# Two-head score products in the row halves of the matrix array, six part products instead of nine

### Which function is being tuned?

```python
h = modulate(ln(x), shift, scale)
qkv = (h @ w_qkv + b_qkv)                       # 16 heads of 9 channels, 512 rows, batch 2
scores = einsum('bhnd,bhmd->bhnm', q, k) * 9 ** -0.5
attn = softmax(scores, axis=-1)
x = x + gate * (einsum('bhnm,bhmd->bhnd', attn, v) @ w_proj + b_proj)
...                                             # experts (block 0) or MLP (block 1)
```

### What does the change do?

Only the six part products with i + j < 3 are kept, so a head has 54 rows (56 with the maximum). Even heads lie on partitions 0 to 63 and odd heads on 64 to 127 of `Qs` and `Ks`, eight pairs deep; a unit of maxima takes tiles of both heads of a pair, and in a slot each maximum product of one half stands next to a score product of the other. The weights' columns, `qk_parts` and the writes follow that layout: 7 part writes for a batch instead of 4. A piece of `Qs` and `Ks` is loaded by 6 key DMAs and 12 query DMAs (9 rows each) instead of 3 and 3, in 2 pieces instead of 3 or 4; of batch 0 GpSimd issues the query loads, and ScalarE six of them at the start. GpSimd does this at the start ahead of its split of the parts of batch 1. Each pair of maxima takes two writes.

```diff
 PARTS = 3
-PAIRS = PARTS * PARTS * HD
-MROW = PAIRS
+TERMS = tuple((i, j) for i in range(PARTS) for j in range(PARTS - i))
+MROW = len(TERMS) * HD
 MPARTS = 2
+HALF = P // 2
+NP = NH // 2
 SROWS = MROW + MPARTS
...
 LATE_FROM = 8
-PIECES = (((0, G), (G, 2 * G), (2 * G, NH)), tuple((h, h + G) for h in range(0, NH, G)))
-PIECES_AT = (((0, 1), (0, 3), (1, 1), (1, 3)), ((1, 3), (2, 0), (2, 2), (3, 0)))
+QK_WRITES = 4 + PARTS
+LOADS = 2 * (PARTS + len(TERMS))
+POOL_LOADS = {(0, 0): len(TERMS), (0, 1): 2 * len(TERMS), (B, 0): 2 * len(TERMS), (B, 1): 2 * len(TERMS)}
+PIECES = (((0, 2), (2, NP)), ((0, NP // 2), (NP // 2, NP)))
+PIECES_AT = (((0, 3), (1, 3)), ((2, 0), (3, 0)))
 def pieces_after(stage):
...
     return u if u is not None and u < B * NH else None
-def tiles_of(stage):
-    return stage[3:5] if stage[0] == "max" and len(stage) > 3 else (0, NT)
+def tile_of(u, k4):
+    return k4 % 2, 2 * (u % 2) + k4 // 2
 def turns_pair(stage):
-    if stage[0] not in ("max", "slot") or tiles_of(stage)[1] < NT:
+    if stage[0] not in ("max", "slot"):
         return None
...
 def m_landed(pair):
-    return (pair % 4, 16 * (pair // 4 + 1)) if 2 * pair < NH else (pair % 4, 16 * ((pair - NH // 2) // 4 + 1))
+    return pair % 4, 32 * ((pair if pair < NP else pair - NP) // 4 + 1)
 def finishes(stage):
...
-        qk_dram = nc.dram_tensor("qk_parts", (B * L, 2, PARTS, HD * NH, N), BF16, kind="Internal").ap()
+        qk_dram = nc.dram_tensor("qk_parts", (B * L, 2, 2, PARTS * HD, NP, N), BF16, kind="Internal").ap()
         mod_dram = nc.dram_tensor("modulation", (L, 3, B, 2, C), F32, kind="Internal").ap()
...
         stored = sem("stored")
+        def load_keys(queue, n, piece):
+            lo, hi = PIECES[n % B][piece]
+            for q in range(2):
+                for i in range(PARTS):
+                    r = HALF * q + HD * TERMS.index((i, 0))
+                    queue.dma_start(Ks[n % B][r:r + HD * (PARTS - i), lo:hi, :],
+                                    qk_dram[n, 1, q, 0:HD * (PARTS - i), lo:hi, :]).then_inc(qk_in[n][piece], 16)
+        def load_queries(queue, n, piece, done, parities=(0, 1)):
+            lo, hi = PIECES[n % B][piece]
+            for q in parities:
+                for i, j in TERMS:
+                    r = HALF * q + HD * TERMS.index((i, j))
+                    queue.dma_start(Qs[n % B][r:r + HD, lo:hi, :],
+                                    qk_dram[n, 0, q, HD * i:HD * (i + 1), lo:hi, :]).then_inc(done, 16)
         block = ctx.enter_context(nc.Block())
...
                     n = B * l + b
-                    parts = qk_dram[n]
-                    main = (HD - 1) * NH
-                    for c, w, r, rows, lo in ((0, 0, 0, main, 0), (1, 1, 0, main, 0),
-                                              (2, 0, 0, NH, main), (2, 1, NH, NH, main)):
-                        if not first <= c < last:
-                            continue
+                    for c in range(first, min(last, 3)):
                         if n == 1:
                             sp.wait_ge(qk_pool, c + 1)
                         else:
                             sp.wait_ge(qk_split, 3 * max(n - 1, 0) + c + 1)
-                        sp.dma_start(parts[w, :, lo:lo + rows, :].rearrange("i r n -> r i n"),
-                                     qkp[n][r:r + rows, c, :, :]).then_inc(qk_out[n], 16)
+                        if c < 2:
+                            for q in range(2):
+                                sp.dma_start(qk_dram[n, c, q].rearrange("(i d) h n -> (d h) i n", i=PARTS)[0:HALF],
+                                             qkp[n][HALF * q:HALF * (q + 1), c, :, :]).then_inc(qk_out[n], 16)
+                        else:
+                            for i_ in range(PARTS):
+                                sp.dma_start(qk_dram[n, :, :, HD * i_ + HD - 1].rearrange("w q h n -> (w q) h n"),
+                                             qkp[n][0:2 * NH, 2, i_, :]).then_inc(qk_out[n], 16)
                 for n, piece in pieces_after(stage):
-                    b, parts = n % B, qk_dram[n]
-                    sp.wait_ge(qk_out[n], 4 * 16)
+                    sp.wait_ge(qk_out[n], QK_WRITES * 16)
                     if n >= B:
                         sp.wait_ge(t_full, scores_ended(n - B))
-                    lo, hi = PIECES[b][piece]
-                    cols, done = slice(lo * N, hi * N), qk_in[n][piece]
-                    src = parts[1].rearrange("j (d h) n -> d j (h n)", h=NH)[:, :, cols]
-                    for i_ in range(PARTS):
-                        r = HD * PARTS * i_
-                        sp.dma_start(Ks[b][r:r + HD * PARTS, lo:hi, :], src).then_inc(done, 16)
-                    src = parts[0].rearrange("i (d h) n -> (i d) (h n)", h=NH)[:, cols]
-                    for j in range(PARTS):
-                        sp.dma_start(Qs[b][j:PAIRS:PARTS, lo:hi, :], src).then_inc(done, 16)
+                    load_keys(sp, n, piece)
+                    if n % B:
+                        load_queries(sp, n, piece, qk_in[n][piece])
                 if stage[0] == "ada" and stage[1:] != (0, 0):
                     _, l, part = stage
                     sp.wait_ge(t_free, T_AT[i + 1])
                     sp.dma_start(mod_dram[l, part], mod_row[l, part]).then_inc(mod_out, 16)
                 if stage == ("max", 0, UNIT_LEAD - 1):
+                    sp.wait_ge(ones_in, 32)
+                    for q in range(2):
+                        sp.dma_start(Ks[1][HALF * q + MROW:HALF * q + SROWS, :, :],
+                                     onesb[:, :].unsqueeze(1).to_broadcast([MPARTS, NP, N])).then_inc(ones_in, 16)
                     sp.wait_ge(mod_out, 16 * (3 * L - 1))
...
                     sp.wait_ge(t_free, T_AT[i + 1])
-                    sp.dma_start(Qs[n % B][MROW:SROWS, h:h + 2, :], mT[:, pair % 2, :]).then_inc(m_in[pair % 4], 16)
+                    for q in range(2):
+                        sp.dma_start(Qs[n % B][HALF * q + MROW:HALF * q + SROWS, h // 2, :],
+                                     mT[MPARTS * NT * q:MPARTS * NT * (q + 1), pair % 2, :]).then_inc(m_in[pair % 4], 16)
         @block.gpsimd
...
             pool.wait_ge(w_split, 1)
-            pool.wait_ge(nat_ready, 2)
             link(G_.memset(Va[1][:, :, :, :], 0.0))
             G_.memset(Va[1][:, :, :, HD:HD + 1], 1.0).then_inc(v_ready[1], 1)
+            pool.wait_ge(qk_out[0], QK_WRITES * 16)
+            load_queries(pool, 0, 0, q_pool[0][0], (0,))
+            load_queries(pool, 0, 1, q_pool[0][1])
+            pool.wait_ge(nat_ready, 2)
             load_raw("proj0")
...
             for i, stage in enumerate(SCHED):
+                for n, piece in pieces_after(stage):
+                    if n == B:
+                        pool.wait_ge(qk_out[n], QK_WRITES * 16)
+                        pool.wait_ge(t_full, scores_ended(n - B))
+                        load_queries(pool, n, piece, q_pool[n // B][piece])
                 pair = turns_pair(stage)
...
             act.wait_ge(ones_ready, 1)
-            for b in range(B):
-                act.dma_start(Ks[b][MROW:SROWS, :, :],
-                              onesb.unsqueeze(1).to_broadcast([MPARTS, NH, N])).then_inc(ones_in, 16)
+            for q in range(2):
+                act.dma_start(Ks[0][HALF * q + MROW:HALF * q + SROWS, :, :],
+                              onesb[:, :].unsqueeze(1).to_broadcast([MPARTS, NP, N])).then_inc(ones_in, 16)
             for i, stage in enumerate(SCHED):
...
                         heads_first(wstk[:, 0:3 * C], wqk_stk[0][:, :])
+                    if stage == ("turn", 0, 1, "a") and i < WHERE[("max", 0, 0)]:
+                        act.wait_ge(qk_out[0], QK_WRITES * 16)
+                        load_queries(act, 0, 0, qk_in[0][0], (1,))
                 elif kind == "qkv":
                     _, l, b, first, last = stage
                     n = B * l + b
-                    if n == 0:
-                        act.wait_ge(ones_in, 16 * B)
                     if n > 1 and first == 0:
-                        act.wait_ge(qk_out[n - 1], 4 * 16)
+                        act.wait_ge(qk_out[n - 1], QK_WRITES * 16)
                     if n == B:
...
                     if g == 0 and k == 0:
-                        act.wait_ge(qk_out[n0], 4 * 16)
+                        act.wait_ge(qk_out[n0], QK_WRITES * 16)
                     for j in range(G):
                         bank = take(t_at + j)
                         if done >= 2 and j == 0:
                             act.wait_ge(p_used, done - 1)
-                        A.activation(probs[:, k % 2, j, :], bank[:, :], ACT.Exp, scale=SCALE).then_inc(t_free, 1)
+                        A.activation(probs[:, k % 2, j ^ 1, :], bank[:, :], ACT.Exp, scale=SCALE).then_inc(t_free, 1)
                 pair = turns_pair(stage)
...
                 u = unit_of(stage)
-                first, last = tiles_of(stage)
                 for k4 in range(NT):
```

(88 more changed lines are left out.)

### What did one profiled run look like?

One profiled execution on the slowest core, in us unless ns is written; L12 is line 12 of the kernel. 1 busy time (PEld: TensorE's weight loads), 2 busy tenths in 40 slices (PEclk: granted clock), 3 DMA queues, 4 the chain that ended last, 5 costly groups with the idle time before them and its releaser, 6 DMA issues.

```text
span 420.0 us, 6271 instructions
## 1 busy us (share of the span) xinstructions
PE 387.5 (92%) x2087; PEld 175.9 (42%) x2087; DVE 295.4 (70%) x835; ACT 220.8 (53%) x441; POOL 99.8 (24%) x182
## 2 busy tenths in 40 slices
PE   8799979999989997999999988789999999988996
PEld 5445312333234232585846635413333333222555
DVE  7964957998987934464499176795988888951743
ACT  1443146787847786505354231335777777687330
POOL 4429995864736200000000001000001010000000
PEclk9999968999989999999999999956999999999999
DMA  7035964459100000000001350000234100000001
GB/s 183 15 106 157 226 110 125 118 147 308 37 2 2 3 0 2 0 2 1 2 0 63 100 167 11 1 0 0 77 88 147 34 2 0 3 0 2 0 2 56
DMA packets 19839, 24.15 MB, mean 58 GB/s; under 512 B 5438, under 2 KB 16083, under 8 KB 19483
## 3 DMA queue, kind: packets, MB, share of 16 engines
q1 hardware_dynamic: 14538, 21.37, 17.0%
q0 software_dynamic: 3808, 1.73, 2.7%
q10 hardware_dynamic: 1460, 0.66, 0.6%
HBM read 19.38 MB, written 4.14 MB: 56 GB/s over the span
## 4 chain that ended last, share of the span: by engine, by line
PE 69%; DVE 19%; ACT 4%; DMA 3%; issue 3%; SPq 1%; DVEq 0%; ACTq 0%
PE bank L1210 13%; PE bank L1376 11%; PE bank L1352 10%; PE bank L1393 9%; PE bank L1336 8%; DVE nmax L997 7%; PE bank L1362 3%; ACT prob L1160 3%; PE bank L1411 2%; PE bank L1339 2%; DMA Qs<-mT 2%; PE bank L1269 2%; PE bank L1303 1%; PE bank L1240 1%; DVE hN L748 1%
## 5 line engine op out<-in xcount | busy, mean ns | idle before, releaser
L997 DVE TENSOR_REDUCE nmax<-bank 128x1 f32<-128x512 f32 x256 | 165.5, 684 | 40.4 <-PE bank L1376 39.6
L1160 ACT ACTIVATE prob<-bank 128x512 f32<-128x512 f32 x256 | 135.5, 602 | 55.4 <-PE bank L1393 48.7
L1376 PE MATMUL bank<-Ks,Qs 81*128 81x512 bf16 x256 | 100.8, 399 | 10.7 <-DVE nmax L997 8.9
L1393 PE MATMUL bank<-Qs,Ks 83*128 83x512 bf16 x256 | 98.7, 398 | 8.8 <-ACT prob L1160 3.8
L1210 PE MATMUL bank<-prob,Va 128*32 128x512 f32 x512 | 72.4, 639 | 0.2
L624 POOL DMA_DIRECT2D Qs<-mT x24 | 13.9, 581 | 242.9 <-ACT mT L1167 208.6
L1376 PEld LDWEIGHTS bank<-Ks,Qs 81*128 81x128 bf16 x256 | 25.6, 100 | 77.6 <-DVE nmax L997 46.7
L1145 ACT ACTIVATE big<-bank 128x512 f32<-128x512 f32 (+1 forms) x46 | 27.5, 597 | 56.9 <-PE bank L1339 56.7
L1352 PE MATMUL bank<-w,big 128*128 128x144 f32 (+1 forms) x320 | 43.8, 303 | 0.4 <-DVE nmax L997 0.4
L1393 PEld LDWEIGHTS bank<-Qs,Ks 83*128 83x128 bf16 x256 | 25.3, 101 | 40.3 <-ACT prob L1160 15.4
L1352 PEld LDWEIGHTS bank<-w,big 128*128 128x128 f32 (+1 forms) x320 | 37.5, 189 | 5.8 <-DVE nmax L997 1.0
(11 more groups left out here) (174 smaller groups left out, 440.9 us busy)
## 6 DMA issues: line engine op xcount, KB each, us to landing
Ks<-qk_parts SPq DMA_DIRECT2D x36, 108.0 KB
Qs<-qk_parts SPq DMA_DIRECT2D x36, 108.0 KB
qk_parts<-prob SPq DMA_DIRECT2D x4, 384.0 KB, 2.6
mod<-modulation SPq DMA_DIRECT2D x5, 288.0 KB, 5.0
Ks<-qk_parts SPq DMA_DIRECT2D x6, 216.0 KB
Qs<-qk_parts SPq DMA_DIRECT2D x6, 216.0 KB
w<-in_L_cond_w_dram SPq DMA_DIRECT2D x3, 432.0 KB, 5.4
w<-in_L_cond_w_dram SPq DMA_DIRECT2D x4, 288.0 KB, 3.3
```

Source lines behind the costliest of these rows:

```text
L997: V.tensor_reduce(nmax[:, half, odd * NT + k:odd * NT + k + 1], bank[:, :], AX.X, ALU.max, negate=True).then_inc(s_free, 1)
L1160: A.activation(probs[:, k % 2, j, :], bank[:, :], ACT.Exp, scale=SCALE).then_inc(t_free, 1)
L1376: M.matmul(bank[:, :], Qs[b][0:MROW, h_, k4 * P:(k4 + 1) * P], Ks[b][0:MROW, h_, :], start=True, stop=True).then_inc(s_full, 1)
L1393: M.matmul(bank[:, :], Ks[b][0:SROWS, h0 + k4, k * P:(k + 1) * P], Qs[b][0:SROWS, h0 + k4, :], start=True, stop=True).then_inc(t_full, 1)
```

### How long did it take before?

| | before |
|---|---|
| median time, us | 425.62 |
| profiled execution, span, us | 420.0 |
| PE busy | 387.5 us (92%) |
| DVE busy | 295.4 us (70%) |
| ACT busy | 220.8 us (53%) |
| POOL busy | 99.8 us (24%) |
| chain that ended last | PE 69%, DVE 19%, ACT 4%, DMA 3%, issue 3% |

### Faster or slower?

The edit cost 2.7% of the run time.

The changed kernel takes 438.39 us, the median of 4 runs (434.8 to 441.67), against 424.98 us before (4 runs): a ratio of 1.0272, 95% interval 1.0201 to 1.0343. It is slower by about 11.5 us by the ratio, 13.4 by the medians. A ratio leaves out the runs that lie more than 1.5% above the fastest of their kernel, a median counts them all. The execution in its profile took 441.67 us, the longest of its runs; what follows rests on waits that the other kernels with the same DMAs repeat, and on timed runs.

The account below looks back on a forecast made before the run. The prediction took VectorE's row maxima, not TensorE, as close to the bound in the slots. From 425.6 us, a gain of 14 and a loss of 10 gave 421.6, stated as 421 us, range 409 to 434.

Parts of the forecast that it names:

- The bound: Slots with maxima: VectorE is close to the bound; removing all its waits there gives at most 18.3 us.
- The gain: 14 us: about 10 from VectorE's waits in slots with maxima, some 4 from slots without and block 1's early maxima.
- the price of GpSimd's loads: Start of block 0: GpSimd issues query loads before splitting batch 1's parts, so the first slot comes some 3 us later.
- the strongest way to the other side: 0.7 us per small load: batch 1 9 us late, first slot 6, block 0's maxima 7; about 433 us; slower by over 1%: 0.33.
- The issue price: Batch 1 in block 1, first piece: 6 + 12 issues on one queue at 0.7 us, 12.6 instead of 4.5.
- The term for batch 1 in block 1: More, smaller key and query loads ahead of batch 1's first product in block 1 cost about 5 us.
- The 2 us for block 0's later maxima: In block 0 the longer load queues hold up writes of maxima, a loss of about 2 us.

### Why was the prediction wrong?

The main cause of the measured outcome: the change issues the query loads of batch 0 from GpSimd at the start of both blocks, where they hold up what stands behind them. Without these loads, and with GpSimd's memset of V back in its old place, the same change takes 418.3 us, 0.982 of the kernel before, where with them it takes 438.4 us, 1.027. The difference is 4.6%, about 19 us. With only block 0's share of the loads moved to SyncE, and nothing else changed, the ratio is already 1.003.

- **The bound was right.** The prediction said that VectorE's row maxima bound the slots and that at most its waits could go. Between the same points eight slots went from 24.4 to 22.3 us, with VectorE busy 21.9 of them. The prediction took half to two thirds of the waits as the gain; in these undisturbed slots four fifths of them went (1.9 us of waits became 0.4).
- **The gain was near its size, but the changed kernel kept little of it.** The prediction forecast 14 us (10 in the slots with maxima, 4 elsewhere). With the overlap of the two halves alone undone, on the kernel without loads on GpSimd, the time rises from 418.3 to 428.9 us: the overlap is worth 10.6 us (by the ratios 2.9%, 12 us; their intervals leave some 6 to 18). Six products instead of nine without the overlap came out no faster than the kernel before, at 1.010 of it with the added DMAs; 54 rows take a row-half, which is what lets two run at once. In the changed kernel's own profile, block 0's slots took 109.2 us, 108.6 before, at a granted clock of 0.84 instead of 0.94; without GpSimd's loads they took 103.3 us at 0.93. These are single executions, and what lowered the clock in them is not shown.
- **The step that failed is the price of GpSimd's loads.** The prediction named the mechanism at the start of block 0 (GpSimd issues loads ahead of its split, SyncE waits for the split ahead of writing the maxima) and priced it at 3 us, 6 in the strongest way to the other side. In the profile the first score product came 11.9 us later; with the loads alone moved to SyncE it comes 9.4 us of that earlier. Putting GpSimd's start back as it was, the memset too, takes the ratio from 1.027 to 1.001, about 11 us; moving the loads alone takes it to 1.003. The prediction counted the shift only partly: 18 loads at 0.5 us are 9 us of GpSimd, and the weight loads and three splits that SyncE waits for all stand behind them. The split began at 48.4 us instead of 35.3. The first maxima were ready at 51.2 us; SyncE issued their write at 60.4.
- **The rest of the late start has another source.** GpSimd began its loads at 34.5 us because the parts that they read were written 5 us late (27.2 us instead of 22.2), before GpSimd had issued any of them. The memset of V, moved ahead beside VectorE's work, is the likely one: in three kernels with it there the write came at 26.3 to 27.2 us, in four with it in its old place at 22.7 to 24.9. What this costs in the whole is not settled: 3.9 us by the medians, 0.2% by the ratios.
- **A whole term was missing.** For block 1's batch 0, whose 24 loads GpSimd issues too, the prediction had no price and gave no reason. GpSimd needed 11.9 us for them, and the first maxima waited 4.45 us. Moving them to SyncE as well took the time from 425.4 to 418.3 us, 7 us, more than the wait itself. The profiles agree: from the end of block 0's slots to block 1's first score product it is 112.4 us in the change, 105.5 without these loads, 104.4 before. TensorE's granted clock shows part of the rest: over the 39 us from the wait to block 1's first slots it was 0.83 with block 1's loads alone on GpSimd, and 0.97 over the 34 us without them.
- **The issue price was wrong the other way.** The prediction's sum reckoned with 0.7 us for a small load, from the 27-row loads before, and allowed only that 9-row loads are "somewhat faster". They measured 0.36 us on SyncE (twelve in 4.27) and 0.5 on GpSimd (18 in 8.98). SyncE could carry all of them: with 42 more issues on its queue the kernel was faster than the one before. The Trainium skill, DMA: Bandwidth & Descriptors, section SWDGE vs HWDGE vs iDMA, says that GpSimd's descriptors are written by software and those of SyncE and ScalarE by hardware, which sets up faster; the 0.5 and 0.36 us agree. (At the prediction's own 0.7 us batch 1 would come 8.1 us late, 12.6 less 4.5; its strongest way says 9.)
- **The term for batch 1 in block 1 was of the right kind, and somewhat high.** It was priced at 5 us; TensorE waited 3.65 us there in the change, 0.70 before, so some 3 us more. Without GpSimd's loads it waits as long (3.96), which that kernel still has to gain. The 2 us for block 0's later maxima were not measured apart.
- **The lower clock came with the loads and not with the overlap.** The changed kernel's mean clock was 0.911 to 0.935 in its runs, before 0.948 to 0.971. Moving the loads, with the memset, brought it to 0.943 to 0.965, and undoing the overlap did not raise it. Behind a wait products run at 1.2 GHz instead of 2.4: eight records of the product with V right behind the late first slot took 1.93 us, and 1.07 later. The kernel before has the same there (1.94), so that stretch is no new loss; the lower clock lies in the slots that follow in block 0 and in block 1's first maxima. How much of the 19 us is wait and how much half clock was not separated.

### What carries over to other kernels?

Before giving DMAs to another engine's queue, read what already stands behind them in that engine's program, and who waits for that: here a split began 13 us late, 9 of them the issue of 18 loads of half a microsecond, and through an in-order queue the first slot came late with it. Price an issue from rows of the same shape and queue, not from the nearest load. Where two engines are close to a bound, read the gain of speeding one as the other's idle time between the same two points, and check the whole stage beside the undisturbed stretch.

### What did the runs show of the hardware?

- A product over the whole array between two half-array products costs far more than its columns. With 256 fillers of 256 columns the kernel took 83 us more, 0.32 us each, where 256 columns pass in about 0.11 us at full clock (half the 0.22 us between products of 512 columns). Part of it is the lost overlap, and part the half clock through block 0's slots. The Trainium skill, TensorEngine Tiling (Array Packing), section Key Properties, says that a change of tiling mode drains TensorE. With the same fillers and no loads on GpSimd it is 0.75 us from filler to filler at full clock, where the three products need about 0.55 us one after the other: that agrees, but the rows do not show the drain apart from other waits.
- In that kernel TensorE was granted half its clock through the larger part of block 0's slots (0.50 from 60 to 173 us) while it was busy nine tenths of the time or more; in block 1's slots, with the same instructions, it mostly had the full clock. What decides between the two no run here shows.
- GpSimd's memset of V and a VectorE copy beside it, in the changed kernel:

```profile
15.48 1.80 POOL L604 MEMSET Va<- 128x2048 f32 x1
15.62 1.71 DVE L704 CAST stN<-rest 128x64 bf16<-128x64 f32 x1
```

The copy, 0.46 us before the change, took 1.71 and ended as the memset did. The Trainium skill, SBUF — State Buffer, section SBUF: two separate sides, says that VectorE and GpSimd share a pair of ports under an exclusive lock; the two ends agree. What the memset's place is worth in time is not settled: with the start's loads moved off GpSimd, the ratio to before was 1.003 with the memset there and 1.001 with it in its old place, the medians 429.3 and 425.4 us.
